# Attention over 16 heads on one core: the values of a head multiplied four key tiles at a time in place of two

**Profiler page.** One profiled execution on the slowest core, in us unless ns is written; L12 is line 12 of the kernel. 1 busy time (PEld: TensorE's weight loads), 2 busy tenths in 40 slices (PEclk: granted clock), 3 DMA queues, 4 the chain that ended last, 5 costly groups with the idle time before them and its releaser, 6 DMA issues.

```text
span 718.0 us, 17425 instructions
## 1 busy us (share of the span) xinstructions
PE 675.7 (94%) x5640; PEld 473.9 (66%) x5640; DVE 546.5 (76%) x1005; ACT 577.0 (80%) x824; POOL 558.2 (78%) x290
## 2 busy tenths in 40 slices
PE   3678879999999999999999999999999998899997
PEld 1336546666666666666666666666666666789897
DVE  4775678888888888888888888888888886576331
ACT  2368678989999899899989989999899996877550
POOL 3124969999999989998989899998999955183490
PEclk9799989999999999999999999999999999999999
DMA  8956589998999999899999999999999870000001
GB/s 273 367 194 207 171 268 317 301 305 289 294 294 286 315 314 298 288 290 301 286 314 315 292 300 295 298 278 303 304 316 300 284 230 7 0 1 30 31 1 59
DMA packets 68445, 172.58 MB, mean 240 GB/s; under 512 B 9409, under 2 KB 26305, under 8 KB 68417
## 3 DMA queue, kind: packets, MB, share of 16 engines
q1 hardware_dynamic: 66304, 164.86, 71.1%
q10 hardware_dynamic: 1152, 4.19, 1.5%
q0 software_dynamic: 960, 3.15, 1.2%
HBM read 161.69 MB, written 10.49 MB: 240 GB/s over the span
## 4 chain that ended last, share of the span: by engine, by line
PE 56%; POOL 24%; issue 7%; DVE 6%; ACT 3%; DMA 2%; DVEq 0%; SPq 0%; POOLq 0%; ACTq 0%
POOL ring L640 23%; PE banks L781 18%; PE banks L770 9%; PE banks L794 9%; PE banks L1196 6%; PE banks L1182 5%; DVE big L697 2%; PE banks L523 2%; PE banks L767 1%; DMA ring<-in_bias 1%; PE banks L1159 1%; DVE ring L679 1%; PE banks L241 1%; PE banks L498 1%; PE banks L580 1%
## 5 line engine op out<-in xcount | busy, mean ns | idle before, releaser
L640 POOL TENSOR_TENSOR ring<-ring,neg_mask 128x1024 f32<-128x1024 f32 x224 | 472.5, 2145 | 39.1 <-DMA ring<-in_bias 39.0
L679 DVE CUSTOM_DVE_ANT_0 ring<-banks,ring 128x1024 f32<-128x1024 f32 x256 | 312.1, 1220 | 72.8 <-issue 59.6
L721 ACT ACTIVATE ring<-ring,neg_max 128x1024 f32<-128x1024 f32 x256 | 294.8, 1152 | 37.8 <-DVE neg_max L679 30.5
L781 PEld LDWEIGHTS banks<-ident,ring 128*128 128x128 f32 x2048 | 237.5, 141 | 66.5 <-DVE big L697 15.2
L781 PE MATMUL banks<-ident,ring 128*128 128x128 f32 x2048 | 269.4, 275 | 4.4 <-DVE big L697 1.7
L742 ACT ACTIVATE big<-banks 128x512 f32<-128x512 f32 x320 | 181.9, 589 | 14.8 <-PE banks L781 14.8
L770 PE MATMUL banks<-k_st,q_st 128*128 128x512 bf16 x512 | 154.1, 383 | 3.9 <-DVE neg_max L679 2.0
L794 PE MATMUL banks<-big,v_st 128*32 128x256 f32 x2048 | 136.4, 385 | 0.0
L697 DVE COPY big<-banks 128x512 f32<-128x512 f32 x192 | 130.9, 682 | 2.6 <-PE banks L781 2.6
L794 PEld LDWEIGHTS banks<-big,v_st 128*32 128x32 f32 x2048 | 53.7, 109 | 43.5 <-issue 21.0
L770 PEld LDWEIGHTS banks<-k_st,q_st 128*128 128x128 bf16 x512 | 42.5, 98 | 52.1 <-DVE neg_max L679 36.2
(11 more groups left out here) (126 smaller groups left out, 541.7 us busy)
## 6 DMA issues: line engine op xcount, KB each, us to landing
ring<-in_bias SPq DMA_DIRECT2D x248, 512.0 KB, 4.9
q_st<-q_parts SPq DMA_DIRECT2D x64, 96.0 KB, 4.3
ring<-in_bias ACTq DMA_DIRECT2D x8, 512.0 KB, 16.3
k_st<-k_parts SPq DMA_DIRECT2D x64, 64.0 KB, 4.1
k_st<-k_parts SPq DMA_DIRECT2D x32, 96.0 KB, 4.2
ctx_all<-in_x SPq DMA_DIRECT2D x2, 1024.0 KB, 9.3
big<-in_mask SPq DMA_DIRECT2D x2, 1024.0 KB, 20.3
w<-in_W POOLq DMA_DIRECT2D x2, 1024.0 KB, 13.6
```

The lines of the kernel that those rows point to most:

```text
L640: pool.tensor_tensor(ring[:, t, :], ring[:, t, :], neg_mask[:, bass.ds(u // H, 1), t, :].rearrange("p o k -> p (o k)"), ALU.add).then_inc( ...
L679: nc.vector.tensor_tensor_reduce(out=ring[:, t, :], in0=banks[:, s:s + 2, :].rearrange("p b n -> p (b n)"), in1=ring[:, t, :], scale=-1.0, ...
L721: act.activation(ring[:, t, :], ring[:, t, :], ACT.Exp, scale=-1.0, bias=neg_max[:, parity, t:t + 1]).then_inc(probs_ready, 1)
L781: last = nc.tensor.transpose(banks[:, pt_bank(half, t), k * P:(k + 1) * P], ring[:, t, kt * P:(kt + 1) * P], ident[:, :])
```

**Timings so far.**

| what | value |
|---|---|
| time, median of 3 runs | 720.01 us (719.32 to 720.2) |
| profiled execution | 719.79 us, its span 718.0 us, granted TensorE clock 0.983 of full |
| busy, TensorE (PE) | 675.7 us, 94% |
| busy, VectorE (DVE) | 546.5 us, 76% |
| busy, ScalarE (ACT) | 577.0 us, 80% |
| busy, GpSimd (POOL) | 558.2 us, 78% |

**Computes.**

```python
x = _ln(src) * (1.0 + scale) + shift
q, k, v = ...                                   # x @ Wq + bq and so on, (B, 16, 1024, 16)
scores = einsum('bhqd,bhkd->bhqk', q / sqrt(16), k) + attention_bias
scores = where(src_mask, -inf, scores)
probs = softmax(scores, axis=-1)
ctx = einsum('bhqk,bhkd->bhqd', probs, v)
x = x + (ctx @ Wo + bo)
h = _ln(x) * g2 + beta2
return x + _gelu2(h @ W1 + b1) @ W2 + b2
```

**Change tried.** The multiplications by the values of the head before stand behind the transposes of tiles 3 and 7, with four key tiles each time, where they stood behind tiles 1, 3, 5 and 7 with two each time. `HALF` is 4. Nothing else differs.

```diff
                     transposes(u, t)
                     if t == 0 and before >= 2:
                         back(pe, u - 2)
-                    if before >= 1 and t % 2:
-                        values(u - 1, 1 - parity, t - 1)
-                        values(u - 1, 1 - parity, t)
+                    if before >= 1 and t % HALF == HALF - 1:
+                        for kt in range(t - HALF + 1, t + 1):
+                            values(u - 1, 1 - parity, kt)
```

**Estimate beforehand.** The prediction took TensorE to set the pace in the heads: waits of 0.47 and 0.6 us less 0.22 us saved make about 0.85 us per head, 25 us over some 30 heads, so 745 us, range 728 to 760 us.

**Outcome.** Change in run time: +4.3%.

The changed kernel took 751.19 us (median of 4 runs, 749.19 to 752.12) against 719.71 us for the kernel before (4 runs): a ratio of 1.0433, with a 95% interval of 1.0409 to 1.0458. That is 31.5 us more.

The account below looks back on a forecast made before the run.

Parts of the forecast that it names:

- TensorE sets the pace, and the blocks of values give the other engines time: In the heads: waits run almost wholly through TensorE, about 15.8 us per head; four 1.00 us value blocks let VectorE and ScalarE catch up.
- The chain from the scores of tile 2 to the transposes of tile 3: Through shifts of tiles 2 and 3 and tile 3's exponential: 0.73, 2.22, 1.25 and 1.15 us, 5.35 us together.
- TensorE's own time over that stretch: From scores of tile 2 to transposes of tile 3, without values and one change: 5.99 - 1.00 - 0.11 = 4.88 us.
- the wait at tile 3: Before the transposes of tile 3, TensorE waits 0.47 us per head for that tile's exponential.
- The wait in tiles 4 to 7: Same chain in the head's second half, two saves of tile 5 ahead of the last exponential on ScalarE: estimated 0.6 us.
- The saving, from two changes fewer between values and scores: On TensorE, scores cost 0.54 us behind values, 0.43 us behind transposes; two changes fewer save 0.22 us per head.
- The sum: Net loss per head 0.47 + 0.6 - 0.22 = about 0.85 us; over some 30 heads 25 us.
- The way to the other side: VectorE and ScalarE settle further ahead, nothing waits, only 0.22 us per head saved: about 713 us; chance of faster 0.14.

**Why the prediction was right, and where it was off.**

The main cause of the 31.5 us: with the values four key tiles at a time, TensorE passes four query tiles with nothing between them and then waits for the exponentials of tiles 3 and 7, since scores run only two tiles ahead of transposes. Its losses at tiles 3, 6 and 7 are 0.67, 0.24 and 0.65 us, and a head grows from 15.81 to 16.81 us, which over 31 heads makes 31 of the 31.5 us. Two runs show it from two sides. With the same long blocks set ahead of the transposes of tiles 3 and 7, where they fill these waits, the kernel took 726.1 us (the kernel before took 721.3 us on that chip). With the exponential cut to half its keys it took 717.8 us, while the same cut left the kernel before at 720.2 us (721.1 us without it on that chip).

- **TensorE sets the pace, and the blocks of values give the other engines time.** This held for the change: before, TensorE's starts show one delay in a head, 0.21 us at tile 0. But that the chain of waits before ran almost wholly through TensorE was misread. From 300 to 342 us it is 64% TensorE, 15% GpSimd and 9% VectorE, and over the whole span 56% TensorE and 24% GpSimd. With one long block behind tile 3 and short ones behind tiles 5 and 7 (734.0 us, against 721.3 us for the kernel before) the wait of 0.60 us stood at tile 3, behind four tiles without a block, and none at tile 7. What counts is where the filler is missing, not that a block is long. The page "Perfetto Trace Analysis" of the Trainium skill (section "Optimizing Scalar/DVE Operations") says that ScalarE or VectorE may cause bubbles (idle gaps) on other engines without being saturated, and that breaking up their instructions can help. The trace agrees on the first: ScalarE is busy 77% of the span and makes TensorE wait. No run here broke instructions up.
- **The chain from the scores of tile 2 to the transposes of tile 3 was put at 5.35 us, and took 5.31 us.** The total is closer than its parts: from shift to shift it took 2.02 us where 2.22 us was put, and from the start of the exponential to the transposes 1.28 us where 1.15 us was put. TensorE's own time over that stretch was put at 4.88 us and is 5.31 - 0.67 = 4.64 us. The stretch it was read from held a wait that was left in: before, the transposes of tile 0 came 310.09 - 309.44 = 0.65 us behind their scores, where 0.44 us is undisturbed. So the wait at tile 3 was put at 0.47 us and is 0.67 us.
- **The wait in tiles 4 to 7 was an estimate of 0.6 us, and cost 0.89 us.** The order on ScalarE, two saves of tile 5 and then the exponential of tile 7, was named; that the transposes of tile 6 would lose 0.24 us as well was not.
- **The saving, from two changes fewer between values and scores, was put at 0.22 us per head and is larger.** Scores behind values still take 0.54 us in place of 0.43 us, which makes the 0.22 us for two changes. But the blocks themselves got shorter: two of 1.86 us in place of four of 1.00 us, 0.28 us more. And the wait of 0.21 us at tile 0 is gone. The page "TensorEngine Tiling (Array Packing)" of the Trainium skill (section "Key Properties") says that a change of tiling mode drains TensorE. The trace fits that: values use 128 by 32 tiles and scores 128 by 128, and two round trips fewer per head were worth 0.50 us here, about 0.25 us each. No run here separates the change of mode from what else differs between these matmuls, such as their types.
- **The sum.** Lost: 1.56 us of waits, and some 0.13 us because the three transposes that start from a standstill hold the next instruction back by 0.04 to 0.05 us more each. Saved: 0.22 + 0.28 + 0.21 = 0.71 us. The net is 0.98 us per head, where 0.85 us was forecast; the losses were put 0.62 us too low and the savings 0.49 us, so most of the error cancels, and that the forecast of 25 us came so near to 31.5 us is partly luck.
- **A rival that the prediction didn't name: late bias sets the pace.** For it speaks that GpSimd, which adds the mask to the bias, waited for bias 37.3 us in 300 us, against 21.3 us before. With a sixteenth of the bias bytes the changed kernel took 748.5 us and the kernel before 717.2 us, 31.2 us apart, so DMA traffic isn't the cause. Against late slots of the bias ring speak two things: VectorE never waited for a mask in that stretch, and with the blocks ahead of the transposes, which frees the slots of tiles 3 and 7 later still, the time fell to 726.1 us. What a run without any bias load would show was not tried.
- **The way to the other side,** in which VectorE and ScalarE are far enough ahead that nothing waits and only the savings remain (713 us), did not come: VectorE stood 1.7 us without scores behind the block of tile 7. It came near to being true only when the exponential was halved: then the changed order took 717.8 us and the old one 720.2 us. TensorE still lost 0.31 us at tile 3 and 0.24 us at tile 7 there, and the profile's chain ran through GpSimd's masks for 91%; which of the two holds a head at 15.69 us is not shown.
- **What is left open:** the long blocks ahead of the transposes still cost 0.7% against the kernel before. Two waits stand in its trace: for VectorE's save of tile 7 at the next tile 0, up to 0.4 us per head and larger than in the kernel before, and of 0.23 us at tile 6 for its exponential. No run took them away.

**What to carry to other kernels.**

On an engine that works in program order, independent work between two dependent steps is what hides their latency; gathering it into fewer, longer blocks saves switches (0.25 us each here) but leaves stretches without cover. Compare, for each stretch, the engine's own time without the filler with the chain through the other engines, and take waits out of the stretch before you call it the engine's own time. If work must be gathered, put it right ahead of the step that would wait, not behind it: that alone brought 751.2 us down to 726.1 us, which is still 0.7% above the short blocks.

**What was not expected of the hardware.**

The exponential over 128 by 512 took 0.72 us and over 128 by 1024 1.15 us, while copies of 128 by 512 from PSUM took 0.59 us; half an exponential costs 63% of a whole one. A block of 32 matmuls of the values took 1.86 us where two of 16 took 2.00 us, so joining two blocks saves 0.14 us inside them, beside the 0.11 us at the scores behind.
